# A chain of token-row scatters made to wait, two by two, for matmuls of the stage beside it

## The chip, the cores and the metric
One core of a Trainium2 chip runs the whole kernel. It has TensorE (PE), VectorE (DVE), ScalarE (ACT), GpSimd (POOL) and SyncE (SP), which each run their own list of instructions in order and meet only at semaphores, and 16 DMA engines. The metric is the device time of one execution in microseconds (us). The kernel before takes 497.81 us, the median of three runs (496.04 to 497.94).

## The reference
A block of 4096 tokens (16 sequences of 256) with 128 channels, all f32: an RWKV attention part with its channel mixing, a layer norm, then a mixture of experts beside a shared expert, and a layer norm again. The change lies in the second half, cut here to what matters:

```python
xf = x.reshape(-1, 128)                                  # 4096 rows
ys = _geglu(xf @ Ws1 + bs1) @ Ws2 + bs2                  # shared expert, every token
logits = (xf @ Wr + br) / 1.5
top_val, top_idx = jax.lax.top_k(logits, 2)              # two of 12 experts
top_w = jax.nn.softmax(top_val, axis=-1)
h = jnp.einsum('nd,edh->enh', xf, We1) + be1[:, None, :]
yE = jnp.einsum('enh,ehd->end', _geglu(h), We2) + be2[:, None, :]
yr = jnp.einsum('end,ne->nd', yE, w)                     # w holds top_w at top_idx, else 0
out = layernorm(x + ys + yr)
```

## The kernel before
The kernel computes only the two chosen experts of each token. It runs in two blocks. The first is the attention part, a pipeline over 8 chunks of 512 tokens, in which routing is done batch by batch behind the chunks; it ends near 227 us.

**The scatters.** Each token goes to two experts, so 4096 x 2 rows (136 numbers: 128 channels and the routing data) are written from `rows_all` in SBUF to slots of `dispatch` in HBM. That is done by 64 indirect DMAs of 128 rows each, issued from POOL (`scatter_rows`, L394). 33 of them (`SENT`) are woven into the first block, the other 31 stand on POOL at the start of the second, behind two memsets of `bias_rows`. Each adds 16 to the semaphore `dispatched` when it has landed. A wait on `slots_ready` stands ahead of the first scatter of each batch of tokens.

**The shared expert (PE L1340, L1348, L1334).** In the second block PE runs `shared_in(c)` and `shared_back(c - 1)` for chunks 0 to 7. `shared_in` is two gate matmuls and then two up matmuls of 128x512; each up matmul adds one to `sh_up`, 16 in all. ACT takes the gelu of the gates (L1273), DVE multiplies the up result by it (L1155), and `shared_back` multiplies by the second weight and adds the bias row by a small bf16 matmul with `bias_rows`. These bias rows come by six small DMAs that SP issues behind POOL's memsets (L1019); ahead of chunk 1 PE waits for the first three. The profile names the PE rows of the bias matmul L1334.

**What waits for the scatters.** POOL itself waits for `dispatched` to reach 64 x 16, then adds the shared expert's output to the tokens in eight steps (L1110), and later issues one scatter of results for each expert tile (L1114). SP waits for it (L1027) ahead of all loads of the expert tiles.

**The expert tiles.** 75 tiles of 128 rows, one expert each. SP issues the loads in one fixed list: rows of tiles 0 to 4 (L1035), then for each tile n the weights of tile n (`load_weights`, L1042, 384 KB into one of five buffers `w1`, which it may reuse once PE has done the up matmuls of tile n - 5), and the rows of tile n + 5 (`load_rows`). The expert of a tile is read from a table of words, so each load has a register load ahead of it. PE does, for each tile, three gate and three up matmuls (L1375, 12 records), a transpose of the rows of tile n + 2 (L1367), and the second layer of tile n - 1 (L1393). DVE multiplies (`act_of`, L1228) and scales the result (`give_y`, L1235), and after `give_y` of every fifth tile (2, 7, 12, ...) it works out the targets of five tiles (`where_to(r)`, L1213), for which it waits until the rows of these five tiles have landed; the last of them is seven tiles ahead. The next `act_of` on DVE stands behind that. A last stage loads the results back, adds, normalises and stores.

Nothing but the order in which the code is written and the semaphores sets the order of the work.

Of the kernel before, what the change touches and what calls it, by code (L numbers as in the profile page):

```python
# [14 lines left out]
def build(nc, x, out, vecs, rows, sqw, wfk, wfv, wrt, ws1, ws2, we1, we2, be1, be2, bs2):  # L15
# [8 lines left out]
    P = 128  # L24
# [13 lines left out]
    SLOTS = K * N  # L38
# [24 lines left out]
    with ctx:  # L63
# [139 lines left out]
        first, cumt = edge_of[:, 0, :], edge_of[:, 1, :]  # L203
# [85 lines left out]
        SENT = 33  # L289
# [93 lines left out]
                last = add(d, ones_bf, 0, m + 1 - d, d == m)  # L383
            last.then_inc(s["prefix_ready"], 1)

        def scatter_rows(g, first, last):

            ng = nc.gpsimd
            for i in range(first, last):
                n, k = i // K, i % K  # L390
                for b, (lo, hi) in enumerate(BATCH):
                    if n == lo * CT and k == 0:
                        g.wait_ge(s["slots_ready"], b + 1)
                ng.indirect_dma_start(dispatch, bass.IndirectOffsetOnAxis(ap=slot_i[:, k, n:n + 1], axis=0), rows_all[:, n, :],  # L394
                                      None).then_inc(s["dispatched"], 16)

# [347 lines left out]
        def over_deviation(g, ve, nm, rs, nmr_, mv_, step, c, ready):  # L744

            ng = nc.gpsimd
            ng.tensor_tensor(ve[:, :], mv_[:, :, 1], eps4[:, :], ALU.add)  # L747
            ng.tensor_tensor(nm[:, :], mv_[:, :, 0], minus4[:, :], ALU.mult).then_inc(step, 1)  # L748
            g.wait_ge(step, c * 2 + 1)
            ng.tensor_tensor(rs[:, :], ve[:, :], half[:, :], ALU.pow).then_inc(step, 1)  # L750
            g.wait_ge(step, c * 2 + 2)
            ng.tensor_tensor(nmr_[:, :], nm[:, :], rs[:, :], ALU.mult).then_inc(ready, 1)  # L752

        @block.gpsimd
        def _(g):
# [47 lines left out]
            def turn(i, at):  # L803
                if i == 11:
                    scatter_rows(g, 9, 12)
                if i == 12:
                    scatter_rows(g, 16, 18)
                if i == 13:
                    scatter_rows(g, 25, 27)
# [176 lines left out]
        s2 = {}  # L986
# [87 lines left out]
        def after2(eng, name, count):  # L1074
            if not (isinstance(count, int) and count <= 0):
                eng.wait_ge(name if not isinstance(name, str) else s2[name], count)

        def last_stage(eng, step):

            def steps(r):  # L1080
                for m in range(YB):
                    step(r * YB + m, m, m % 2, r * (YB // 2) + m // 2, r)

            steps(0)
            if CH // YB > 2:
                with eng.Fori(1, CH // YB - 1) as r:
                    steps(r)
            steps(CH // YB - 1)

        def chunk_ahead(c, m, r):  # L1090

            return None if isinstance(c, int) and c == CH - 1 else (c + 1, (m + 1) % YB, r + (m + 1) // YB)

        def later(c):

            return not (isinstance(c, int) and c == 0)

        @experts.gpsimd
        def _(g):
            ng = nc.gpsimd  # L1100
            ng.memset(bias_rows[:, BS2:BS2 + C], 0.0).then_inc(s2["rows_zero"], 1)
            ng.memset(bias_rows[:, 0:BS2], 0.0).then_inc(s2["rows_zero"], 1)

            scatter_rows(g, SENT, SLOTS // P)

            g.wait_ge(s["dispatched"], SLOTS // P * 16)
            for c in range(CH):
                at = slice(c * CT, (c + 1) * CT)
                g.wait_ge(s2["sh_taken"], c + 1)
                ng.tensor_tensor(x_all[:, at, :], x_all[:, at, :], shared_out[:, at, :], ALU.add).then_inc(s2["sh_added"], 1)  # L1110

            for n in range(TILES):
                g.wait_ge(s2["yo_ready"], n + 1)
                ng.indirect_dma_start(routed, bass.IndirectOffsetOnAxis(ap=goes_to[n // U % DB][:, n % U:n % U + 1], axis=0), yo[n % YO][:, :],  # L1114
                                      None).then_inc(scattered[n % YO], 16)

            def deviation(c, b):
                g.wait_ge(s2["fin_ready"], c * 2 + 2)
                after2(g, "fin_out", c - 1)
                over_deviation(g, fve[b], fne[b], frs[b], fnm[b], fmv[b], s2["fin_pow"], c, s2["fin_nmr"])  # L1120

            def add_first(c, m, r):
                at = ds(c * CT, CT)
                g.wait_ge(y_loaded[m], (r + 1) * 32)
                ng.tensor_tensor(x_all[:, at, :], x_all[:, at, :], y_first[:, at, :], ALU.add).then_inc(s2["first_added"], 1)  # L1125

            def step(c, m, b, uses, r):
                if later(c):
                    deviation(c - 1, 1 - b)
                ahead = chunk_ahead(c, m, r)  # L1130
                if ahead:
                    add_first(*ahead)

            add_first(0, 0, 0)
            last_stage(g, step)
            deviation(CH - 1, 1)
# [328 lines left out]
```

## Time and profile before
| | us |
|---|---|
| median of 3 runs | 497.81 |
| runs | 496.04, 497.81, 497.94 |
| profiled execution | 496.83 |
| its span, first to last instruction | 495.1 |

| engine | busy us | share |
|---|---|---|
| PE | 385.5 | 78% |
| DVE | 314.8 | 64% |
| POOL | 286.1 | 58% |
| ACT | 268.7 | 54% |

All times in rows are microseconds from the first instruction of the profiled execution, unless marked ns. In rows of a timeline the columns are start, duration, engine, line, operation, output<-input, shapes and how many instructions in a row are merged, then in brackets the idle time ahead of it and who ended it. Where rows are merged, the duration runs from the first start to the last end. An f32 matmul leaves more than one record: one of 128x512 leaves two. SPq marks instructions of SP's queue. Rows of waits tell who waited for whom: us in total, times, longest. Rows of windows give, for a stretch, its length, the busy us and count of PE, of its weight loads (PEld), of DVE, ACT and POOL, the granted clock of TensorE (1.00 is 2.4 GHz, 0.50 is 1.2 GHz), the busy share of the DMA engines and GB/s. The clock's mean over the execution was 0.923.

### The profile page before, as it was taken

To read this page: it belongs to the slowest core of one execution; us is meant where nothing else is said; L and a number is where in the kernel's file an instruction comes from. 1 tells how busy PE (TensorE), PEld (TensorE's weight loads), DVE (VectorE), ACT (ScalarE), POOL (GpSimd) and SP (SyncE) were. 2 spreads that over 40 slices of the span, in tenths; PEclk is the share of its full clock that TensorE was granted. 3 is DMA by queue.
4 is the path that set the end of the run, shared out by engine and by line. 5 is a ranking of instruction groups with operands and counts; after the bars stand their busy time and mean duration, and the time that the engine had idled before them with its cause. 6 is when DMAs were issued, how large, how long until landed. Compare 5 with 4: busy or idle time off the path is not lost.

```text
span 495.1 us, 9915 instructions
## 1 busy us (share of the span) xinstructions
PE 385.5 (78%) x2610; PEld 313.6 (63%) x2610; DVE 314.8 (64%) x1064; ACT 268.7 (54%) x644; POOL 286.1 (58%) x370
## 2 busy tenths in 40 slices
PE   0276699999799948747999799999999999995000
PEld 0133357766577646544666699999999999995000
DVE  4679899999989994533523255666566555553461
ACT  2483779999777827612233355555545454442252
POOL 3765759778376776666777533444444444333791
PEclk9987899999899979976999999999999999999555
DMA  4299600000000100111321566666766666660932
GB/s 145 85 191 389 180 1 0 2 0 2 2 18 7 40 23 18 35 34 40 91 86 53 172 236 233 225 234 231 249 230 227 240 234 234 219 234 29 354 89 64
DMA packets 49260, 64.08 MB, mean 129 GB/s; under 512 B 9916, under 2 KB 32188, under 8 KB 49208
## 3 DMA queue, kind: packets, MB, share of 16 engines
q1 hardware_dynamic: 44760, 54.08, 32.8%
q0 software_dynamic: 4448, 9.38, 5.7%
q8 instruction: 23, 0.38, 0.3%
q14 instruction: 29, 0.24, 0.1%
HBM read 20.87 MB, written 13.91 MB: 70 GB/s over the span
## 4 chain that ended last, share of the span: by engine, by line
PE 43%; POOL 4%; DMA 2%; issue 1%; ACT 1%; DVE 1%; SPq 1%; DVEq 0%; ACTq 0%; POOLq 0%
PE bank L1375 21%; PE bank L1393 10%; PE bank L1340 5%; PE bank L1348 3%; PE bank L1367 2%; POOL rows_all L1125 1%; POOL frs L750 1%; PE bank L1334 1%; DMA bias_rows<-bpart 1%; DMA xnT_all<-routed_rows 1%; ACT ash L1315 1%; DMA routed_rows<-yo,goes_to 0%; POOL fne L748 0%; PE bank L1360 0%; POOL fnm L752 0%
## 5 line engine op out<-in xcount | busy, mean ns | idle before, releaser
L1114 POOL DMA_INDIRECT routed_rows<-yo,goes_to x75 | 71.8, 958 | 100.7 <-DVE yo L1235 100.7
L1375 PE MATMUL bank<-xT,w 128*128 128x128 f32 x900 | 117.5, 280 | 1.3 <-DVE actT L1228 0.6
L1375 PEld LDWEIGHTS bank<-xT,w 128*128 128x128 f32 x900 | 106.7, 192 | 3.3 <-DVE actT L1228 1.0
L1300 ACT ACTIVATE gl<-bank,tile_bias 128x128 f32<-128x128 f32 x225 | 66.2, 365 | 55.7 <-PE bank L1375 55.0
L1228 DVE SCALAR_TENSOR_TENSOR actT<-bank,tile_bias,gl 128x128 f32<-128x128 f32 x225 | 65.3, 345 | 33.6 <-PE bank L1375 27.1
L394 POOL DMA_INDIRECT dispatched_rows<-rows_all,slot_i x64 | 63.2, 987 | 17.9 <-issue 17.9
L1393 PE MATMUL bank<-we_sb,actT 128*128 x450 | 62.9, 276 | 1.0 <-DVE yo L1235 0.9
L1393 PEld LDWEIGHTS bank<-we_sb,actT 128*128 128x128 f32 x450 | 56.1, 192 | 1.8 <-issue 1.7
L1235 DVE TENSOR_SCALAR yo<-bank,goes 128x128 f32<-128x128 f32 x75 | 26.3, 350 | 35.5 <-PE bank L1334 35.5
L747 POOL TENSOR_TENSOR veps<-mv,eps 128x4 f32<-128x4 f32 x32 | 11.3, 353 | 45.6 <-DVE mv L471 45.6
L878 PE MATMUL bank<-hT,mixa 128*128 128x512 f32 x48 | 30.1, 713 | 9.2 <-ACT hT L654 9.2
L750 POOL TENSOR_TENSOR rstd<-veps,half 128x4 f32<-128x4 f32 x32 | 35.4, 1107 | 2.5
L865 PE MATMUL bank<-ident,z 128*128 128x128 f32 x64 | 11.1, 302 | 32.0 <-ACT z L627 24.7
L945 PEld LDWEIGHTS bank<-wfv_sb,kf 128*128 128x128 f32 x256 | 31.2, 201 | 6.8 <-ACT kf L711 4.8
L1294 ACT ACTIVATE xT<-bank 128x128 f32<-128x128 f32 x75 | 20.8, 277 | 26.8 <-PE bank L1367 24.8
L945 PE MATMUL bank<-wfv_sb,kf 128*128 128x128 f32 x256 | 31.7, 285 | 2.8 <-ACT kf L711 2.8
L1340 PE MATMUL bank<-xnT_all,ws_sb 128*128 128x512 f32 x64 | 30.9, 628 | 2.7 <-DMA bias_rows<-bpart 1.4
L927 PE MATMUL bank<-xk,wfk_sb 128*128 128x512 f32 x64 | 32.2, 611 | 0.2 <-DVE xk L562 0.2
L865 PEld LDWEIGHTS bank<-ident,z 128*128 128x128 f32 x64 | 8.3, 155 | 36.4 <-issue 32.1
L1155 DVE SCALAR_TENSOR_TENSOR ash<-bank,v_sb,gsh 128x512 f32<-128x512 f32 x16 | 11.3, 747 | 29.2 <-PE bank L1334 27.0
L879 PE MATMUL bank<-hT,mixb 128*128 128x512 f32 x48 | 27.4, 655 | 0.0
L546 DVE RECIPROCAL rec<-nd 128x512 f32<-128x512 f32 x8 | 26.8, 3346 | 0.0
(196 smaller groups left out, 780.7 us busy)
## 6 DMA issues: line engine op xcount, KB each, us to landing
w<-we_sb SPq DMA_DIRECT2D x75, 384.0 KB
x_all<-dispatched_rows SPq DMA_DIRECT2D x75, 68.0 KB, 1.9
we_sb<-we SPq DMA_DIRECT2D x1, 4608.0 KB
rows_all<-x SPq DMA_DIRECT2D x8, 256.0 KB, 2.9
x_all<-routed_rows SPq DMA_DIRECT2D x8, 256.0 KB, 4.6
xnT_all<-routed_rows SPq DMA_DIRECT2D x8, 256.0 KB, 5.0
out<-ash SPq DMA_DIRECT2D x8, 256.0 KB, 2.3
routed_rows<-yo,goes_to POOLq DMA_INDIRECT x75
```

The source lines that it names most:

```text
L394: ng.indirect_dma_start(dispatch, bass.IndirectOffsetOnAxis(ap=slot_i[:, k, n:n + 1], axis=0), rows_all[:, n, :], None).then_inc(s["dispat ...
L750: ng.tensor_tensor(rs[:, :], ve[:, :], half[:, :], ALU.pow).then_inc(step, 1)
L878: nt.matmul(o, mixa[:, n, :], hT[:, :, 1:T + 1], start=True, stop=False)
L879: nt.matmul(o, mixb[:, n, :], hT[:, :, 0:T], start=False, stop=True).then_inc(s[name], 1)
L927: nt.matmul(pf[j % 2][:, :], wfk_sb[:, j * P:(j + 1) * P], xk2[:, :], start=True, stop=True).then_inc(s["fk_ready"], 1)
L945: last = nt.matmul(pkv[:, n * P:(n + 1) * P], kf[:, j, n * P:(n + 1) * P], wfv_sb[:, j, :], start=j == 0, stop=j == HF - 1)
L1114: ng.indirect_dma_start(routed, bass.IndirectOffsetOnAxis(ap=goes_to[n // U % DB][:, n % U:n % U + 1], axis=0), yo[n % YO][:, :], None).th ...
L1228: nv.scalar_tensor_tensor(actT[n % UA][:, at], ps_a[j][:, 0:P], tile_bias[:, j, n:n + 1], gl[n % 2][:, at], ALU.add, ALU.mult).then_inc(s2 ...
L1300: na.activation(gl[n % 2][:, j * P:(j + 1) * P], ps_g[j][:, 0:P], ACT.Gelu, bias=tile_bias[:, HK + j, n:n + 1]).then_inc(s2["gelu_ready"], 1)
L1340: nt.matmul(sh_ps[half_ + j][:, :], ws1_sb[:, (half_ + j) * P:(half_ + j + 1) * P], xnT_all[:, c * W:(c + 1) * W], start=True, stop=True). ...
L1375: return nt.matmul(to[:, 0:P], w1[m][:, off:off + P], xT[m][:, :], start=True, stop=True)
L1393: nt.matmul(ps_y[:, 0:C], actT[m][:, j * P:(j + 1) * P], we2_sb[:, ds(e, 1), j, :].rearrange("p a c -> p (a c)"), start=j == 0, stop=False)
```

## The change
`scatter_rows` gets a fourth argument, a semaphore. Where one is given, every second scatter, counted from the second, first waits on POOL for one more count of it: the 2nd scatter for count 1, the 4th for count 2, up to the 30th for count 15. The 31st has no wait of its own. Only the call for the 31 scatters of the second block passes one, `sh_up`, to which PE adds one at the end of each of the 16 up matmuls of the shared expert. The calls in the first block pass none and stay as they were. No instruction is moved on any engine.

```diff
@@ -383,7 +383,7 @@
-        def scatter_rows(g, first, last):
+        def scatter_rows(g, first, last, paced=None):
@@ -391,6 +391,8 @@
                     if n == lo * CT and k == 0:
                         g.wait_ge(s["slots_ready"], b + 1)
+                if paced is not None and (i - first) % 2 == 1:
+                    g.wait_ge(paced, (i - first) // 2 + 1)
                 ng.indirect_dma_start(dispatch, bass.IndirectOffsetOnAxis(ap=slot_i[:, k, n:n + 1], axis=0), rows_all[:, n, :],
                                       None).then_inc(s["dispatched"], 16)
@@ -1101,7 +1103,7 @@
-            scatter_rows(g, SENT, SLOTS // P)
+            scatter_rows(g, SENT, SLOTS // P, s2["sh_up"])
             g.wait_ge(s["dispatched"], SLOTS // P * 16)
```

## Rows read from the trace of the kernel before

**Rows 1.** The page: the chain that ended last by line, and DMA issues (last: median landing).
```profile
PE bank L1375 21%; PE bank L1393 10%; PE bank L1340 5%; PE bank L1348 3%; PE bank L1367 2%; POOL rows_all L1125 1%; POOL frs L750 1%; PE bank L1334 1%; DMA bias_rows<-bpart 1%; DMA xnT_all<-routed_rows 1%; ACT ash L1315 1%; DMA routed_rows<-yo,goes_to 0%; POOL fne L748 0%; PE bank L1360 0%; POOL fnm L752 0%
...
x_all<-dispatched_rows SPq DMA_DIRECT2D x75, 68.0 KB, 1.9
```

**Rows 2.** Timeline of POOL: first and last of the 31 scatters, what follows.
```profile
229.50 0.96 POOL L394 DMA_INDIRECT dispatched_rows<-rows_all,slot_i  x1 [0.16 <-issue]
...
267.38 0.96 POOL L394 DMA_INDIRECT dispatched_rows<-rows_all,slot_i  x1 [0.30 <-issue]
269.73 7.40 POOL L1110 TENSOR_TENSOR rows_all<-rows_all,xnT_all 128x512 f32<-128x512 f32 x6 [1.40 <-DMA dispatched_rows<-rows_all,slot_i]
...
287.14 0.98 POOL L1114 DMA_INDIRECT routed_rows<-yo,goes_to  x1 [4.36 <-DVE yo L1235]
```

**Rows 3.** Waits of SP over the whole span.
```profile
SPq L1027 <- DMA dispatched_rows<-rows_all,slot_i: 15.9, 1, 15.9
...
SPq L1042 <- PE bank L1375: 0.3, 1, 0.3
```

**Rows 4.** Timeline of SP: its first loads of rows and weights.
```profile
270.24 3.78 SPq L1035 DMA_DIRECT2D x_all<-dispatched_rows  x5
274.56 0.59 SPq L1042 DMA_DIRECT2D w<-we_sb  x1
...
284.65 0.34 SPq L1035 DMA_DIRECT2D x_all<-dispatched_rows  x1
```

**Rows 5.** Timeline of SP: the weights of tile 69.
```profile
433.10 0.50 SPq L1042 DMA_DIRECT2D w<-we_sb  x1
```

**Rows 6.** Timeline of PE: first layer of tiles 68, 69 and 70.
```profile
435.43 1.56 PE L1375 MATMUL bank<-xT,w 128*128 128x128 f32 x12
...
437.65 1.90 PE L1375 MATMUL bank<-xT,w 128*128 128x128 f32 x12
...
440.57 1.58 PE L1375 MATMUL bank<-xT,w 128*128 128x128 f32 x12
```

**Rows 7.** Timeline of PE: `shared_in` of chunks 6 and 7, first expert matmuls.
```profile
265.29 3.65 PE L1340 MATMUL bank<-xnT_all,ws_sb 128*128 128x512 f32 x8
...
270.95 3.65 PE L1340 MATMUL bank<-xnT_all,ws_sb 128*128 128x512 f32 x8
...
282.54 1.58 PE L1375 MATMUL bank<-xT,w 128*128 128x128 f32 x12 [0.49 <-ACT xT L1294]
```

**Rows 8.** Timeline of DVE: first `yo`, and three of the 15 `where_to`.
```profile
286.51 0.35 DVE L1235 TENSOR_SCALAR yo<-bank,goes 128x128 f32<-128x128 f32 x1 [0.49 <-PE bank L1334]
...
289.01 0.16 DVE L1213 TENSOR_TENSOR other<-x_all,own_code 128x5 f32<-128x5 f32 x1
...
378.55 0.22 DVE L1213 TENSOR_TENSOR other<-x_all,own_code 128x5 f32<-128x5 f32 x1 [0.25 <-DMA x_all<-dispatched_rows]
...
437.41 0.17 DVE L1213 TENSOR_TENSOR other<-x_all,own_code 128x5 f32<-128x5 f32 x1 [1.34 <-DMA x_all<-dispatched_rows]
```

**Rows 9.** Waits of DVE from 280 to 460 us.
```profile
DVE other L1213 <- DMA x_all<-dispatched_rows: 5.0, 6, 2.0
```

**Rows 10.** Line L1340: duration in ns, shortest, median, longest; first and last start.
```profile
L1340 PE MATMUL bank<-xnT_all,ws_sb x64: 592/593/1192, 227.9 to 274.0; 128*128 128x512 f32 x64
```

**Rows 11.** Timeline of ACT: the gelus of chunk 7.
```profile
272.10 1.51 ACT L1273 ACTIVATE gsh<-bank,v_sb 128x512 f32<-128x512 f32 x2 [0.35 <-PE bank L1340]
```

**Rows 12.** Windows: the DMA engines behind the transfer of tile 0's weights.
```profile
277.20:277.80 0.60, 0.00 (x0) 0.00 (x0) 0.60 (x2) 0.20 (x1) 0.32 (x1) 1.00 0.01 3
```

**Rows 13.** Timeline of PE: `shared_in` of chunk 0, and of chunk 1.
```profile
227.86 5.27 PE L1340 MATMUL bank<-xnT_all,ws_sb 128*128 128x512 f32 x8 [1.29 <-PEq L1008]
...
234.76 3.70 PE L1340 MATMUL bank<-xnT_all,ws_sb 128*128 128x512 f32 x8 [1.36 <-DMA bias_rows<-bpart]
```

**Rows 14.** Windows: the granted clock around an idle stretch of PE.
```profile
176.00:180.00 4.00, 0.00 (x0) 0.00 (x0) 3.90 (x6) 1.65 (x4) 3.66 (x4) 0.99 0.06 19
180.00:184.00 4.00, 1.72 (x7) 1.35 (x8) 3.72 (x18) 1.45 (x2) 1.94 (x2) 0.50 0.10 35
```

## The prediction, made before the changed kernel had run
> **What bounds the kernel now.** I read the chain that ended last, then the engines' timelines around the 31 scatters, then the waits of the stage behind them. The chain puts nearly all of the time behind 230 us on PE [rows 1], and neither POOL's scatters nor SP's loads have a share. Read alone, that says the scatters are off the path. The waits say otherwise.
>
> Call the shared expert, PE from 227.9 to 280.6 us, stage S, and the 75 expert tiles behind it stage E. The reader is to see four things.
> First, POOL issues its 31 scatters in one unbroken run, one each 1.263 us: the first at 229.50, the last at 267.38 [rows 2], so 37.88 / 30. The first addition behind them, which waits for all 64 to have landed, starts at 269.73, which is 2.35 us behind the start of the last scatter.
> Second, SP waits for the same thing: 15.9 us, its one wait of size between the pad rows and stage E [rows 3]. Its first row load goes out at 270.24, 2.86 us behind the start of the last scatter [rows 4]. From there SP's loads of rows and weights run as one chain.
> Third, SP is slower than PE in stage E. The weights of tile 0 are issued at 274.56, those of tile 69 at 433.10 [rows 4, 5]: 158.54 / 69 = 2.298 us a tile. PE's tiles stand 2.22 us apart where nothing disturbs them (435.43, 437.65) [rows 6]. And SP isn't held by PE: its wait for a free weights buffer comes to 0.3 us in all [rows 3], so it can't run faster when PE is late.
> Fourth, SP starts with a lead and uses it up. Tile 0's weights are issued 8.0 us before PE starts on them (274.56 against 282.54) [rows 4, 7]. Every fifth tile DVE works out where five rows go (`where_to`), which needs rows loaded up to seven tiles ahead. The first such step in the loop finds them there; from 378.55 each of the last six waits for a row, 0.25 us in the first of them, 1.34 in the last, 5.0 in all [rows 8, 9]. The 1.34 us reach PE: tile 69 lasts 1.90 instead of 1.56 us and tile 70 starts at 440.57, 2.92 behind it instead of 2.22 [rows 6]. So by the end of stage E it is SP's chain, which hangs on the last scatter, that dates everything.
>
> **The change.** It adds 15 waits on POOL and nothing else: scatter 2k (counting from 1) may go once up matmul k of stage S has ended. Nothing is removed and no order is changed. Queued behind the waits on POOL are the scatters, the eight additions and the output scatters; behind the semaphore of the scatters waits SP with all of stage E's loads.
>
> When is the last scatter issued? The 30th waits for up matmul 15, the first of chunk 7. Chunk 7's four matmuls (two gate, two up) are eight records, 3.65 us from 270.95 to 274.60; a record lasts 0.593 us [rows 7, 10], so they start (3.65 - 0.593) / 7 = 0.437 apart. Up matmul 15 is the fifth and sixth: it ends at 270.95 + 5 x 0.437 + 0.593 = 273.73. That a matmul counts only behind its second record shows on ACT: in the same chunk the first gelu starts at 272.10, just behind 270.95 + 0.437 + 0.593 = 271.98 [rows 11]. From a releaser's end to an indirect DMA's start on POOL: DVE's first `yo` ends at 286.51 + 0.35 = 286.86 [rows 8], the scatter of it starts at 287.14 [rows 2], so 0.28. The 30th scatter starts at 274.01, the 31st, without a wait, at 274.01 + 1.26 = 275.27.
> Is POOL free then? A chunk of S takes 5.66 us (265.29 to 270.95) [rows 7] and releases four scatters, 5.05 us of POOL. In chunk 6 the first pair may go at 265.29 + 2.78 + 0.28 = 268.35, the second follows at 270.88 and is issued by 273.4. That is before 274.01, so nothing is carried over.
> The last scatter moves from 267.38 to 275.27: **7.9 us later**, and SP's chain with it: first row load 278.1, weights of tile 0 at 282.45.
>
> What lies beside it? In stage E nothing else has its cover changed but POOL's eight additions, now 277.6 to about 287.6; the first `yo` came at 286.86 before [rows 8] and comes at least 2.5 us later now, so they hide. The cover of the loads is what goes. The transfer of w0 is over at 277.2: in the 0.6 us from there the DMA engines are 0.01 busy, before the next one starts [rows 12]. That is 2.6 us from issue, and there were 5.3 us to spare before 282.54. Now it is over at 282.45 + 2.6 = 285.05, so PE starts stage E 2.5 us later. The first `where_to` in the loop needs row 9, issued at 284.65 and landed at 286.55 by a landing of 1.9 [rows 1, 4], while DVE came for it at 289.01 [rows 8], 2.5 us to spare. Now DVE waits 7.9 - 2.5 = 5.4 us past its old time there. By the ninth round the old spare is gone, and there the whole 7.9 us stand. Since every input of stage E is at most 7.9 us later, and the last `where_to` exactly that, its end moves by 7.9, and the last stage behind it.
>
> Two costs are unknown. (a) The small bias copies, whose landing releases PE at 234.76 after 1.36 us, share the engines with scatters 1 to 4. Scatter 2 now waits for up matmul 1, the sixth of the eight records that end at 227.86 + 5.27 = 233.13: 233.13 - 2 x 0.437 = 232.26 [rows 13], so it goes at 232.5 instead of 229.50 + 1.26 = 230.76. If that lets the copies land earlier, stage S and up matmul 15 come earlier by up to 1.36. The lower bound is a gain of 1.36, the upper zero. I take zero: a scatter moves 68 KB, as a row load does, which has landed after 1.9 us [rows 1], and the copies' own two-byte elements are there either way.
> The Trainium skill, "DMA: Bandwidth & Descriptors", section "Queues, rings and completion order", says that a semaphore's write waits for every earlier write of that DMA engine, whatever the queue. By that rule the copies' semaphore waits for scatters in flight, which speaks for (a); no row here separates it from the copies' own time, and it would turn the sum into a gain of up to 1.36 on the 7.9.
> (b) PE now has nothing but two transposes between 280.8 and 285.05. After 4 us without a matmul from 176 the granted clock was at its lower level, 0.50, from 180 to 184 [rows 14]. Four such microseconds in the first tiles would cost PE 2 us. That gives a start 4.5 us late, still under 7.9, so it is absorbed by the debt to SP. It counts at zero, with 2 us as the upper end if stalls of that length come back late in stage E.
>
> The sum: 0 (waits on POOL themselves) + 7.9 (last scatter, carried by SP to the end) + 0 + 0. The profiled execution took 496.83 us, 495.1 of span and 1.7 around it; it becomes 504.7. It lies 1.0 under the median of the runs, 497.81, for which I forecast **505.7 us**.
>
> **The rivals.**
> R1, the bias copies: 505.7 - 1.4 = 504.3, by (a). For it, PE does wait 1.36 us there; against it, the two-byte copies.
> R2, SP catches up: if SP were slowed by PE after all, only the first tiles' loss would stay, 2.5 us by the weights to 4.4 by DVE (5.4 less about 1 us that PE has before it needs `actT`): 500.3 to 502.2. Against it stand the 0.3 us of [rows 3] and the six waits of [rows 9].
> R3, not slower: the waits don't bind. If each record of an f32 matmul counted up the semaphore, the 15th count would fall in chunk 3, before 255 us, and the scatters would end when POOL can: at 267.38 or up to two of its 1.26 us steps later, less the 1.36 of (a), so about 497.8 - 1.4 = 496.4 to 499. It decides from the point where the last scatter starts no later than 267.4. ACT's start at 272.10 [rows 11] speaks against it.
> R4, more than 7.9: idle gaps lower PE's clock late in stage E, or SP is held up once more: 2 us on top, 507.7.
>
> **How the numbers follow.** Forecast 0.68, R1 0.12, R2 0.08, R3 0.04, R4 0.08. The range takes in the forecast with 1.0 us of scatter between runs, all of R1 (504.3 - 1.3 = 503.0) and most of R4: 502.8 to 507.6; R2 and R3 stay out, with a part of R4. A measurement of this kernel tells about 0.5% (2.5 us) from no change. Slower by more: all but R3 and the lower half of R2, with some allowance, 0.93. Within: 0.05. Faster by more: 0.02, a part of R3.
>
> **What would show it.** In the trace of the changed kernel: the last of the scatters of line 396 starts at about 275.3; the run of them has gaps before every second one; SP's first row load is at 278.1, tile 0's weights at 282.4, PE's first expert matmul at 285 to 287; DVE waits for a row in every round of `where_to`, not only in the last six; the sum of those waits grows from 5.0 to 10 us or more; the last `where_to` is at 445.3. I am wrong if SP's first row load isn't 7 to 8 us later, or if it is and the last `where_to` isn't: then SP has caught up (R2). If PE's first chunks of stage S start before 234.7, R1 holds.

## The result, and the profile after

The changed kernel takes **505.31 us** (median of 9 runs, 502.81 to 508.72) against 497.76 for the kernel before (10 runs): a ratio of 1.0154, interval 1.0128 to 1.0180. The forecast was 505.7, in a range of 502.8 to 507.6. The profiled execution took 504.59 us, with a span of 502.9. In the changed kernel all lines behind the edit have numbers higher by two: `where_to` is L1215, SP's row loads L1037 and its weight loads L1044.

The chain that ended last has changed owner. In the kernel before it was PE from 230 us on [rows 1]. Now more than a quarter of the span is SP's own queue (L1040 is the register load ahead of a weight load); shares by engine, then by line:

```profile
SPq 27%; PE 10%; issue 7%; POOL 5%; DMA 3%; DVE 1%; ACT 1%; ACTq 0%; DVEq 0%; POOLq 0%
SPq L1044 8%; SPq L1037 7%; SPq L1040 7%; PE bank L1342 4%; SPq L1032 4%; PE bank L1350 2%; PE bank L1377 2%; POOL frs L752 1%; POOL rows_all L1127 1%; DMA bias_rows<-bpart 1%; PE bank L1395 1%; POOL dispatched_rows L396 1%; DMA xnT_all<-routed_rows 1%; ACT ash L1317 1%; DMA x_all<-dispatched_rows 1%
```

POOL, at the start of the second block and at the end of its scatters (for [rows 2]):

```profile
228.64 0.20 POOL L1103 MEMSET bias_rows<- 128x128 bf16 x1 [3.02 <-POOLq L1010]
...
230.32 0.96 POOL L396 DMA_INDIRECT dispatched_rows<-rows_all,slot_i  x1 [0.16 <-issue]
234.19 0.96 POOL L396 DMA_INDIRECT dispatched_rows<-rows_all,slot_i  x1 [2.90 <-PE bank L1342]
...
243.02 0.96 POOL L396 DMA_INDIRECT dispatched_rows<-rows_all,slot_i  x1 [0.30 <-issue]
248.30 0.95 POOL L396 DMA_INDIRECT dispatched_rows<-rows_all,slot_i  x1 [4.31 <-PE bank L1342]
...
276.58 0.96 POOL L396 DMA_INDIRECT dispatched_rows<-rows_all,slot_i  x1 [0.91 <-PE bank L1342]
277.84 0.95 POOL L396 DMA_INDIRECT dispatched_rows<-rows_all,slot_i  x1 [0.31 <-issue]
280.19 9.82 POOL L1112 TENSOR_TENSOR rows_all<-rows_all,xnT_all 128x512 f32<-128x512 f32 x8 [1.39 <-DMA dispatched_rows<-rows_all,slot_i]
```

The gaps of 0.91 us are the pacing at its steady rate, one for each chunk of stage S, since a chunk lasts 5.66 us and four scatters 5.05. The gap of 4.31 is not that: it waits for the first up matmul of chunk 2, ahead of which PE has some small matmuls to do, and that chunk was slow. In e7 below, which has the same waits and a chunk 2 of 3.70 us, the gap at this place is 3.11. PE's timeline, chunks 2 and 7 (for [rows 7]), and the first three expert tiles:

```profile
243.48 5.40 PE L1342 MATMUL bank<-xnT_all,ws_sb 128*128 128x512 f32 x8
...
273.50 3.65 PE L1342 MATMUL bank<-xnT_all,ws_sb 128*128 128x512 f32 x8
...
287.92 2.68 PE L1377 MATMUL bank<-xT,w 128*128 128x128 f32 x12 [3.31 <-DMA w<-we_sb]
...
290.60 1.97 PE L1377 MATMUL bank<-xT,w 128*128 128x128 f32 x12
...
293.24 1.56 PE L1377 MATMUL bank<-xT,w 128*128 128x128 f32 x12
```

Chunk 2 lasts 5.40 us where it lasted 3.70 before, and tiles 0 and 1 are slow too. The windows (columns as in [rows 14]) show a lower granted clock in both places:

```profile
243.50:246.00 2.50, 2.50 (x5) 1.02 (x5) 0.92 (x6) 0.69 (x1) 0.48 (x1) 0.56 0.32 92
...
288.00:290.00 2.00, 2.00 (x11) 2.00 (x12) 1.97 (x3) 1.10 (x3) 2.00 (x2) 0.54 0.66 231
290.00:292.00 2.00, 2.00 (x13) 2.00 (x13) 0.91 (x4) 0.94 (x4) 0.00 (x1) 0.61 0.66 230
```

SP's first loads and its wait for the scatters (for [rows 3, 4]); a wait of L1044 on PE isn't in the list any more:

```profile
280.70 3.78 SPq L1037 DMA_DIRECT2D x_all<-dispatched_rows  x5
285.02 0.59 SPq L1044 DMA_DIRECT2D w<-we_sb  x1
...
SPq L1029 <- DMA dispatched_rows<-rows_all,slot_i: 25.6, 1, 25.6
```

DVE's first `where_to`, the last one, and its waits for rows over all (for [rows 8, 9]):

```profile
286.16 0.20 DVE L1215 TENSOR_TENSOR other<-x_all,own_code 128x5 f32<-128x5 f32 x1 [5.29 <-DMA x_all<-dispatched_rows]
286.39 1.19 DVE L1217 TENSOR_TENSOR moved<-x_all,other 128x10 f32<-128x10 f32 x1
287.61 1.20 DVE L1220 TENSOR_TENSOR goes<-moved,x_all 128x10 f32<-128x10 f32 x1
288.85 1.18 DVE L1222 CAST goes_to<-goes 128x5 uint32<-128x5 f32 x1
...
445.15 0.17 DVE L1215 TENSOR_TENSOR other<-x_all,own_code 128x5 f32<-128x5 f32 x1 [1.93 <-DMA x_all<-dispatched_rows]
...
DVE other L1215 <- DMA x_all<-dispatched_rows: 13.1, 14, 5.3
```

DVE now waits for rows in 14 of the 15 rounds, 13.1 us in all, where it was 6 and 5.0. The 5.29 us ahead of the first `where_to` are new: that step found its rows there before, and the forecast looked only at those behind it.

### The profile page after: what moved, and what is told of

It reads as the page before. It is cut to its first block, busy times and chain, and to the rows that moved or that the text cites. A ratio compares the mean times of both kernels' runs of the same rounds, so it can differ in the third digit from the quotient of the medians.

```text
span 502.9 us, 9916 instructions
## 1 busy us (share of the span) xinstructions
PE 392.7 (78%) x2610; PEld 317.5 (63%) x2610; DVE 318.0 (63%) x1064; ACT 269.1 (54%) x644; POOL 285.7 (57%) x370
## 4 chain that ended last, share of the span: by engine, by line
SPq 27%; PE 10%; issue 7%; POOL 5%; DMA 3%; DVE 1%; ACT 1%; ACTq 0%; DVEq 0%; POOLq 0%
SPq L1044 8%; SPq L1037 7%; SPq L1040 7%; PE bank L1342 4%; SPq L1032 4%; PE bank L1350 2%; PE bank L1377 2%; POOL frs L752 1%; POOL rows_all L1127 1%; DMA bias_rows<-bpart 1%; PE bank L1395 1%; POOL dispatched_rows L396 1%; DMA xnT_all<-routed_rows 1%; ACT ash L1317 1%; DMA x_all<-dispatched_rows 1%
## 5 line engine op out<-in xcount | busy, mean ns | idle before, releaser
L1377 PE MATMUL bank<-xT,w 128*128 128x128 f32 x900 | 119.1, 283 | 4.4 <-DMA w<-we_sb 3.3
L1377 PEld LDWEIGHTS bank<-xT,w 128*128 128x128 f32 x900 | 108.2, 194 | 6.9 <-issue 4.7
L947 PEld LDWEIGHTS bank<-wfv_sb,kf 128*128 128x128 f32 x256 | 32.5, 208 | 6.5 <-ACT kf L713 4.8
L947 PE MATMUL bank<-wfv_sb,kf 128*128 128x128 f32 x256 | 33.0, 292 | 2.8 <-ACT kf L713 2.8
L1342 PE MATMUL bank<-xnT_all,ws_sb 128*128 128x512 f32 x64 | 33.5, 672 | 1.9 <-PEq L1010 1.3
```

The lines of the kernel that those rows point to most:

```text
L947: last = nt.matmul(pkv[:, n * P:(n + 1) * P], kf[:, j, n * P:(n + 1) * P], wfv_sb[:, j, :], start=j == 0, stop=j == HF - 1)
L1342: nt.matmul(sh_ps[half_ + j][:, :], ws1_sb[:, (half_ + j) * P:(half_ + j + 1) * P], xnT_all[:, c * W:(c + 1) * W], start=True, stop=True). ...
L1377: return nt.matmul(to[:, 0:P], w1[m][:, off:off + P], xT[m][:, :], start=True, stop=True)
```

## Two traces on one scale

The first block doesn't always last the same: POOL's first memset behind it starts at 227.82 before and at 228.64 after. And PE's clock in stage S comes in two patterns that have nothing to do with the change, since kernels with and without the waits show both: either chunk 0 takes 5.3 to 5.5 us and chunk 2 3.70, or they take 6.1 and 5.40. So the table counts from that memset and gives the pattern. All numbers are from timelines, in us, one execution for each kernel.

| kernel (experiment) | chunk 2 | SP's first row load | PE's tile 0 | last `where_to` | PE's last tile |
|---|---|---|---|---|---|
| before | 3.70 | 42.42 | 54.72 | 209.59 | 221.57 |
| e1, last wait only | 3.70 | 50.31 | 58.03 | 215.53 | 227.70 |
| e2, two up matmuls earlier | 3.70 | 44.65 | 54.70 | 210.27 | 222.45 |
| e3, only SP late | 3.70 | 47.42 | 54.85 | 212.39 | 224.38 |
| e9, before, SP's list mended | 3.70 | 42.38 | 54.72 | 206.07 | 218.76 |
| e4, only POOL's additions late | 5.40 | 42.48 | 56.40 | 209.65 | 221.63 |
| changed kernel | 5.40 | 52.06 | 59.28 | 216.51 | 228.49 |
| e5, changed, one read | 5.40 | 52.00 | 59.36 | 212.46 | 225.15 |
| e6, before, one read | 5.40 | 42.51 | 56.41 | 207.76 | 220.45 |
| e10, changed, SP's list mended | 5.40 | 51.99 | 56.43 | 212.75 | 225.44 |
| e7, changed, early weights | 3.70 | 50.29 | 54.74 | 210.25 | 222.79 |
| e8, before, early weights | 5.40 | 42.39 | 56.48 | 209.62 | 221.86 |
| e11, before, two matmuls more | 5.42 | 42.41 | 56.49 | 210.11 | 222.14 |
| e12, changed, two matmuls more | 5.42 | 52.09 | 59.34 | 217.88 | 229.86 |

In e11 and e12 the 5.42 us hold two matmuls more than the others, each as short as in a chunk of 3.70.

Times with their ratio to the kernel before (medians; 5 to 12 runs of each, 17 to 23 of before):

| | us | ratio | interval |
|---|---|---|---|
| e1 | 505.44 | 1.0163 | 1.0141 to 1.0185 |
| e2 | 499.47 | 1.0049 | 1.0032 to 1.0066 |
| e3 | 500.65 | 1.0081 | 1.0058 to 1.0105 |
| e4 | 497.23 | 0.9990 | 0.9974 to 1.0005 |
| e5 | 500.35 | 1.0062 | 1.0044 to 1.0081 |
| e6 | 495.13 | 0.9962 | 0.9946 to 0.9978 |
| e7 | 500.11 | 1.0069 | 1.0047 to 1.0092 |
| e8 | 496.20 | 0.9989 | 0.9966 to 1.0013 |
| e9 | 495.70 | 0.9961 | 0.9944 to 0.9978 |
| e10 | 501.31 | 1.0076 | 1.0059 to 1.0092 |
| e11 | 498.73 | 1.0028 | 1.0009 to 1.0047 |
| e12 | 507.23 | 1.0190 | 1.0172 to 1.0208 |

The three chips used gave the kernel before 497.61 (e1 to e4), 496.75 (e5 to e8) and 497.44 us (e9 to e12), so ratios are what is compared between groups. The ratio on record isn't the quotient of the two medians; for e3 the two differ by 0.2%.

## The experiments

**e1: one wait instead of fifteen**, and **e2: every wait for two up matmuls fewer.**
```diff
# e1, on the changed kernel
-                if paced is not None and (i - first) % 2 == 1:
+                if paced is not None and i == last - 2:
# e2, on the changed kernel
-                if paced is not None and (i - first) % 2 == 1:
-                    g.wait_ge(paced, (i - first) // 2 + 1)
+                if paced is not None and (i - first) % 2 == 1 and i - first >= 5:
+                    g.wait_ge(paced, (i - first) // 2 - 1)
```


> The changed kernel with one wait instead of 15: only the 30th scatter waits, for up matmul 15. Theory A (SP's chain of loads is dated by the last scatter, and it dates the end): the last scatter starts where it does in the changed kernel, so the time is the changed kernel's, about 505 us, and SP's first row load comes about 2.9 us behind the last scatter's start. Rival B (the pacing itself costs: fourteen more waits, gaps between scatters, other company on the DMA engines): most of the 7.6 us goes away with the fourteen waits, 498 to 501.

> The changed kernel with every wait for two up matmuls fewer (the 30th scatter waits for 13, the 6th for 1, the first two waits are gone). Theory A: up matmul 13 ends at 268.1 on the clock of the trace before, so the last scatter starts at 269.6 instead of 267.4, 2.2 us late, and the time is 497.8 + 2.2 = 500.0. Rival B (thirteen paced waits still cost what fifteen do): about 504.

e1 costs what the changed kernel costs (1.0163 and 1.0154, intervals overlap). The fourteen other waits, the gaps and the other company on the DMA engines are worth nothing that can be measured; rival B falls. Its POOL timeline shows the one wait, of 8.21 us, and the same two last scatters behind it:

```profile
264.52 0.95 POOL L396 DMA_INDIRECT dispatched_rows<-rows_all,slot_i  x1 [0.30 <-issue]
273.68 0.95 POOL L396 DMA_INDIRECT dispatched_rows<-rows_all,slot_i  x1 [8.21 <-PE bank L1342]
274.94 0.95 POOL L396 DMA_INDIRECT dispatched_rows<-rows_all,slot_i  x1 [0.30 <-issue]
```

e2 came to +0.49%, 2.4 us (1.9 between the medians), against 2.2 expected; its first row load is 44.65 - 42.42 = 2.23 late. So the cost follows the date of the last scatter, not the number of waits.

**e3: only SP late**, and **e4: only POOL's additions late**, both on the kernel before.
```diff
# e3
             sp.wait_ge(s2["pads_placed"], E * 16)
+            sp.wait_ge(s2["sh_up"], CH * HS)
# e4
             g.wait_ge(s["dispatched"], SLOTS // P * 16)
+            g.wait_ge(s2["sh_up"], CH * HS)
             for c in range(CH):
```


> The kernel before, scatters unpaced, but SP waits for all 16 up matmuls behind its wait for the scatters, ahead of its first row load. Theory A: the 16th ends at 274.60, SP's first row load moves from 270.24 to about 275.15, 4.9 us late, and the end with it: 502.7. Rival C (SP catches up within the expert tiles, since it had 8 us of lead at the first): the tiles start where they did, 282.5, and the time is within 1 us of 497.8.

> The kernel before, scatters unpaced, SP untouched, but POOL waits for all 16 up matmuls ahead of its eight additions, so that they start near 274.7 instead of 269.7 and end near 285. Theory A: nothing hangs on them before the first result at 286.9, so 497.8, within 0.5. Rival D (POOL's later work is what costs, by its own queue or beside DVE in the first tiles): 499 or more.

e4 costs nothing (0.9990, the interval holds 1). e3 is slower by 0.81% (2.9 to 5.2 us; 3.0 between the medians): lateness of SP alone, with no scatter moved and tile 0 started on time (54.85 against 54.72), reaches the end, and rival C falls. Its chain has 27% in SPq as the changed kernel's has. Such a share alone proves little: e1 costs what the changed kernel costs, DVE waits for rows 12 times in it, 12.9 us, and its chain has 34% in PE and 1% in SPq. The expected 4.9 us lie within e3's interval. In its trace less comes through: SP's first row load is 47.42 - 42.42 = 5.00 late, as expected, and the last `where_to` only 212.39 - 209.59 = 2.80. SP won 2.2 us back on the way in that execution.

**e5 to e8: SP made faster, or given a lead.** One read keeps the expert number of a tile in a register from its row load to its weight load. Early weights puts the first five weight loads ahead of the wait for the scatters.
```diff
# one read: e5 on the changed kernel, e6 on the kernel before
             def load_rows(n):
...
+                expert[n] = sp.snap(at & 15).with_bounds(min_val=0, max_val=E - 1)
...
             def load_weights(n):
-                at = sp.value_load(word[0:1, n:n + 1])
-                e = sp.snap(at & 15).with_bounds(min_val=0, max_val=E - 1)
+                e = expert.pop(n)
# early weights: e7 on the changed kernel, e8 on the kernel before
-            sp.wait_ge(s["dispatched"], SLOTS // P * 16)
-            sp.wait_ge(s2["pads_placed"], E * 16)
...
             for n in range(U):
+                load_weights(n)
+            sp.wait_ge(s["dispatched"], SLOTS // P * 16)
+            sp.wait_ge(s2["pads_placed"], E * 16)
+            for n in range(U):
                 load_rows(n)
             for n in range(TILES):
-                load_weights(n)
+                if n >= U:
+                    load_weights(n)
```


> The changed kernel, all 15 waits kept, but SP reads each tile's word once, for its rows and later its weights, instead of twice. That saves one register load (0.54 us) a tile, so SP needs about 1.65 us a tile against PE's 2.23 and can catch up. Theory A (the loss is carried to the end by SP being slower than PE): only the start is left, weights of tile 0 landed 2.5 us late, and the 2.0 us of stalls that the kernel before has in the expert tiles go too: 499 to 500.5. Rival E (the loss isn't carried by SP, it is lost at the start for good): 505.

> The kernel before with the one read of each word. Theory A: DVE's waits for rows in the expert tiles (5.0 us) go to zero, PE runs 75 tiles at 2.228, and its last tile starts 2.0 us earlier (447.4 instead of 449.4): 495.8. Rival E: no change.

> The changed kernel, all 15 waits kept, but SP issues the weights of tiles 0 to 4 ahead of its wait for the scatters, since they don't hang on them. Theory A: SP's chain behind the wait is five weight loads of 1.13 us shorter, 5.7 us, so of the 7.9 us 2.2 are left, and PE can start on tile 0 where it did: 498 to 500. Rival E (what counts is the start of the expert tiles alone): 497.8, since the start isn't late any more. Rival B (pacing itself costs): 504 or more.

> The kernel before with the weights of tiles 0 to 4 issued ahead of SP's wait for the scatters. Theory A: SP has 5.7 us more lead, more than the 5.0 us that DVE waits for rows over all, so these waits go: 495.8. Rival E: no change, since PE starts on tile 0 where it did.

e6 is 0.38% faster than the kernel before, 1.6 us between the medians of the group, and in its trace DVE waits for no row at all: SP did bound the kernel before. e5 takes the changed kernel from 1.0154 to 1.0062, into the range expected. DVE waits for rows once, ahead of its first `where_to`, so SP bounds nothing behind it. e7 comes to 1.0069, a little above its range (500.11 for 498 to 500). e8 missed: a gain of 0.4% was expected and 0.11% measured, with an interval that holds zero. Its trace, of the slowest of its 12 executions, shows where the lead went. SP's waits, and its first weight load behind tile 4's:

```profile
SPq L1039 <- PE bank L1377: 7.4, 1, 7.4
...
289.11 0.52 SPq L1039 DMA_DIRECT2D w<-we_sb  x1
```

There are five weights buffers. With all five filled early, SP waits 7.4 us until PE has freed the first, and tile 5's weights go out 289.11 - 230.84 = 58.27 us behind the memset, where the kernel before had them at 285.79 - 227.82 = 57.97. A lead can't outgrow the buffers; a faster SP wins anew with each tile.

Between e5 and e6, which differ by the 15 waits alone, there is 1.0062 / 0.9962 = 1.0100, 5.0 us. So even with a fast SP 5 us are lost to the pacing, where the forecast's rival R2 had priced the start of stage E at 2.5 to 4.4. PE's first two tiles, in e5 and then in e6, show what it is made of:

```profile
287.46 2.72 PE L1379 MATMUL bank<-xT,w 128*128 128x128 f32 x12 [3.45 <-DMA w<-we_sb]
...
290.18 1.93 PE L1379 MATMUL bank<-xT,w 128*128 128x128 f32 x12
...
285.00 1.57 PE L1377 MATMUL bank<-xT,w 128*128 128x128 f32 x12 [0.50 <-ACT xT L1296]
...
286.52 1.50 PE L1377 MATMUL bank<-xT,w 128*128 128x128 f32 x12
```

From the memset, tile 0 starts 59.36 - 56.41 = 2.95 late for want of its weights, and the two tiles take 1.15 and 0.43 longer at the lower clock: 4.53 of the 225.15 - 220.45 = 4.70 by which the last tile is late.

**e9 and e10: both changes to SP's list**, on the kernel before and on the changed one (the diffs above together, except that tiles 0 to 4 keep a read of their own for their weights).

> The kernel before with both changes to SP's list: each word read once, and the weights of tiles 0 to 4 issued ahead of the wait for the scatters. Theory A: once SP is faster than PE its lead is worth nothing more, so this is the kernel with one read again, 1.6 to 2.0 us under the kernel before. More than that would say that the start of the expert tiles was also held by SP.

> The changed kernel, all 15 waits kept, with both changes to SP's list. Theory A: the scatters still end 7.9 us later, but nothing of it is carried: the weights of the first tiles are there, SP needs 1.65 us a tile, and only DVE's first step waits for the rows of tiles 0 to 4 (up to about 1.3 us). So 0 to 1.3 us above the unpaced kernel with both changes, that is at or under the kernel before: 496 to 497.5. Rival B (pacing itself costs, beside SP): 499 or more.

e9 is e6 again (0.9961 and 0.9962): once SP is faster than PE, lead is worth nothing more. e10 is the miss that told most: 1.0076, 501.3 us, where at most 497.5 was expected, and no faster than e5. Its timelines show where. DVE's first `where_to`:

```profile
285.90 0.29 DVE L1224 TENSOR_TENSOR other<-x_all,own_code 128x5 f32<-128x5 f32 x1 [5.22 <-DMA x_all<-dispatched_rows]
286.22 1.20 DVE L1226 TENSOR_TENSOR moved<-x_all,other 128x10 f32<-128x10 f32 x1
287.46 1.19 DVE L1229 TENSOR_TENSOR goes<-moved,x_all 128x10 f32<-128x10 f32 x1
288.69 1.18 DVE L1231 CAST goes_to<-goes 128x5 uint32<-128x5 f32 x1
289.78 1.79 DVE L1239 SCALAR_TENSOR_TENSOR actT<-bank,tile_bias,gl 128x128 f32<-128x128 f32 x6
```

POOL at the same time, and PE in tiles 1 and 2:

```profile
280.00 9.83 POOL L1121 TENSOR_TENSOR rows_all<-rows_all,xnT_all 128x512 f32<-128x512 f32 x8 [1.39 <-DMA dispatched_rows<-rows_all,slot_i]
...
286.43 0.83 PE L1386 MATMUL bank<-xT,w 128*128 128x128 f32 x6
290.17 1.00 PE L1386 MATMUL bank<-xT,w 128*128 128x128 f32 x6 [2.90 <-DVE actT L1239]
...
292.42 2.71 PE L1386 MATMUL bank<-xT,w 128*128 128x128 f32 x12
```

The window behind that wait:

```profile
292.00:294.00 2.00, 2.00 (x11) 1.94 (x11) 0.35 (x1) 0.73 (x2) 0.63 (x1) 0.50 0.65 231
```

PE started tile 0 on time here, since its weights had long been there. But DVE stands in `where_to` until the rows of tiles 0 to 4 have landed (285.9), and then its three small operations take 1.2 us each instead of 0.17, the length of one of POOL's additions (9.83 / 8 = 1.23), which run until 289.83. PE gets its `actT` 2.90 us late, and then its clock stands at 0.50 from 292 to 294: tile 2 takes 2.71 us instead of 1.56. By DVE's second `where_to`, at 67.86 from the memset where e6 has it at 62.87, all of the 4.99 us by which the last tile is later than e6's are lost. So the additions don't hide behind the later scatters: they meet DVE's first `where_to`. Its three small operations take 3.57 us instead of about 0.5, and PE waited 2.90, so an estimate from these rows is that PE would not have waited without the additions. No kernel here moved them away from it, so that isn't shown. In e4, too, they met it and its operations took 1.20 us, and nothing was lost: there the rows had landed early, `where_to` began at 280.94 and was done before PE's first `actT` was due, at 286.42. In e7 PE waits 2.88 us in the same way. In e5 it waits for nothing between tiles 0 and 2, since its weights came later than DVE.

The Trainium skill, "SBUF — State Buffer", section "Who interferes with whom", says that a VectorE instruction with two SBUF inputs contends with a GpSimd instruction that reads SBUF, and that the port pair they share is an exclusive lock. The rows agree: `moved` and `goes` have two SBUF inputs and each lasts as long as one addition. But the cast behind them, with one input, took 1.18 us too, which that sentence doesn't cover; in e5, where it started at 289.48 behind the last addition, it took 0.17.

**e11 and e12: PE late in stage S**, by two gate matmuls of chunk 2 done ahead of the real one, whose bank they leave to be overwritten; e11 on the kernel before, e12 on the changed one.
```diff
                     for j in range(HS):
                         after2(t, free, c * HS - HS + j + 1)
+                        if c == 2 and name == "sh_gate" and j == 0:
+                            for _ in range(2):
+                                nt.matmul(sh_ps[half_ + j][:, :], ws1_sb[:, (half_ + j) * P:(half_ + j + 1) * P],
+                                          xnT_all[:, c * W:(c + 1) * W], start=True, stop=True)
```


> The kernel before with two extra gate matmuls in chunk 2 of the shared expert, whose result is overwritten: PE is 2 x 0.87 = 1.75 us later from there on, as it is where its clock falls back in that stage. Theory A: scatters and SP's chain don't hang on PE here, SP dates the end and the 2.0 us of stalls in the expert tiles take the loss up: within 0.5 us of the kernel before. Rival F (PE's time in that stage always counts): 1.75 us above it.

> The changed kernel with the same two extra matmuls. Theory A: up matmul 15 is 1.75 us later, so the last scatter, SP's chain and the end are too, less what SP may win back: 1.0 to 1.75 us above the changed kernel, 506.3 to 507.1 where the kernel before is at 497.7. If it stays at 505.3, a late PE doesn't reach the end through the waits.

e12 came 0.1 us above its range: 1.0190 / 1.0154 = 1.0035, 1.8 us above the changed kernel, though the two intervals overlap a little. Its trace is clearer. Against e1, whose chunk 2 takes 3.70, SP's first row load is 52.09 - 50.31 = 1.78 later, as much as chunk 7 is (44.90 for 43.13 from the memset): a late PE does reach SP through the waits. e11 missed: +0.28% (0.09 to 0.47), about 1.3 us, where at most 0.5 was expected. In its profiled execution PE's last tile is 222.14 - 221.57 = 0.57 later than before, so why the runs lose more stays open. The times don't tell the two cases apart by more than their intervals.

## Why the prediction was right, point by point

**The place.** That the scatters are off PE's chain and yet date the end through SP was the step that carried the forecast. e3 and e6 show it, and the waits of `where_to`.

**When the last scatter goes.** Forecast 7.9 us later. In e1, whose chunk 2 has the same clock as the kernel before, SP's first row load is 50.31 - 42.42 = **7.89** late. The step from up matmul 15 to the last scatter was right to two hundredths: 277.84 - 273.50 = 4.34 behind chunk 7's start, for 4.32. The absolute dates (275.3, 278.1) were missed: they came at 277.84 and 280.70. Of the 2.6 us, 0.8 is a longer first block and about 1.7 the slow chunk 2 (5.40 for 3.70). The forecast didn't have this term: PE's clock in stage S was nobody's business while the scatters ran free (e4 has the slow chunk 2 too, and its row load is at 42.48), and the waits pass it on to SP: 52.06.

**How much of it is carried.** Forecast: all of it. In the traces: 215.53 - 209.59 = **5.94** of 7.89 in e1, 2.80 of 5.00 in e3, 216.51 - 209.65 = **6.86** of 9.58 between e4 and the changed kernel. By them this is the term that was mis-sized. How much too large it was isn't settled. The profiled executions of e1, e2 and e3 are each the fastest of their kernel's, and e12, whose first row load has the changed kernel's date (52.09 for 52.06), has its last tile 1.37 us later. Between the medians e1 loses 7.8 us, nearly all of 7.89.

That something is won back shows in SP's pace. It goes from the weights of tile 0 to those of tile 69 in 158.54, 158.12 and 158.36 us in the kernels whose SP isn't late (before, e4, e11), and in 156.05 in the changed kernel, 156.68 in e1, 156.77 in e3, 157.54 in e12 and 157.57 in e2. The step behind the error is "SP isn't held by PE, so it can't run faster when PE is late". The first half holds, the second doesn't. One part of it is seen: some of SP's row loads take longer to issue, as the first of this pair of the kernel before (SP, then POOL):

```profile
314.10 1.18 SPq L1035 DMA_DIRECT2D x_all<-dispatched_rows  x1
...
313.93 0.96 POOL L1114 DMA_INDIRECT routed_rows<-yo,goes_to  x1 [1.27 <-DVE yo L1235]
```

Between the weights of tile 0 and those of tile 69, 7 issues take over 0.5 us in the kernel before, 4.39 us above the usual 0.34 each, and 5 in the changed kernel, 2.34 above. That is 2.05 of the 2.49 us between the two. For e1 it doesn't do: 10 such issues, 3.66 above, make 0.73 of 1.86. Nor is their cause shown. POOL's result scatters come every 2.2 us and most row loads overlap one: in the kernel before 6 of 49 that do are long, and 2 of the 21 that don't. What lets SP run faster stays open.

**The sum** was right in part by luck. It left out that PE's clock in stage S would count, 1.7 us at SP's first row load, and it took all of the lateness as carried; in the traces these errors have opposite signs and nearly cancel. They give 5.9 to 6.1 for e1, without the slow chunk, and 6.9 for the changed kernel with it, where the forecast had 7.9 and the medians give 7.6. The difference between the last is of the size by which executions of the changed kernel differ (5.9 us from end to end, 3.1 for the kernel before) and isn't settled here.

**The unknown costs.** (a), the bias copies: the chain has them at 5.39 us in the changed kernel and 5.34 before, though the second scatter started only at 234.19. With fewer scatters beside them they landed no earlier, so R1 falls; PE waited less for them (0.58 for 1.36) only because it was late itself. (b), PE's clock after the pause: right as a price, tiles 0 and 1 took 2.68 and 1.97 us instead of 1.56, 1.5 us of the 2 allowed, and in the changed kernel it is covered by the debt to SP. e5 shows it where that cover is gone.

**What the forecast said would hide.** POOL's additions. They hide from the result scatters, as it said, but not from DVE; this was not looked at, though the trace of the kernel before had a hint, its first `where_to` beside one addition (DVE, then POOL):

```profile
278.23 0.53 DVE L1213 TENSOR_TENSOR other<-x_all,own_code 128x5 f32<-128x5 f32 x1
...
277.48 1.26 POOL L1110 TENSOR_TENSOR rows_all<-rows_all,xnT_all 128x512 f32<-128x512 f32 x1 [0.35 <-ACT xnT_all L1277]
```

It didn't change the sum, since PE's weights came late and SP's chain is longer.

**The rivals.** R2 didn't come about: the last `where_to` is late, not only the first tiles. e5 made it true, and there it costs 5.0, the late weights and the lower clock that the forecast had priced apart, as (b). R3: the waits did bind. R4, 2 us more: one of nine runs lies above 507.7, the median does not, and nothing here shows a cause for it.

## What to carry to other kernels

A chain of waits that ends on one engine says nothing on how near the next one is: look for the engine whose lead shrinks from tile to tile, and ask what dates its first instruction. A wait put on something "off the path" dates everything that waits for its last part, and it also hands on a delay of the engine it waits for. And when work is moved later, ask what it now runs beside, not only who waits for it.

## What the hardware showed that was not expected

Small DVE operations on SBUF (128x10) took 1.19 us instead of 0.17 while POOL added 128x512 tiles of 1.23 us each. PE's clock in stage S differs between executions of kernels that do the same up to there, 3.70 or 5.40 us for the same eight records, with the waits and without. In e10 a pause of PE of 2.90 us was followed by a clock of 0.50 from 292 to 294; in e7 the same pause, 2.88 us, was not:

```profile
289.17 1.00 PE L1379 MATMUL bank<-xT,w 128*128 128x128 f32 x6 [2.88 <-DVE actT L1232]
290.00:292.00 2.00, 2.00 (x19) 1.91 (x18) 0.91 (x4) 0.85 (x4) 0.14 (x1) 1.00 0.47 167
```

Now and then SP took 0.6 to 1.2 us instead of 0.34 to issue a load, and no cause for it is shown.
